# Pair interactions of a recommendation tower: eight steps put two pairs on the partitions and are summed by TensorE

**Trace summary.** The page is one execution under the profiler, slowest core; times in us unless marked ns, Lnnn a source line. Parts: engine busy times, 40 slices in busy tenths (PEclk is TensorE's granted clock), DMA queues, the critical chain, the costliest instruction groups (busy, mean ns, idle before and its releaser), DMA issues.

```text
span 79.4 us, 1401 instructions; the slowest of 8 cores (78.6 to 79.4 us)
## 1 busy us (share of the span) xinstructions
PE 69.5 (87%) x318; PEld 36.5 (46%) x318; DVE 60.7 (76%) x99; ACT 50.6 (64%) x385; POOL 59.0 (74%) x91
## 2 busy tenths in 40 slices
PE   2998897696899699999999799888999999896980
PEld 2394556273255234933344152313592464591950
DVE  0383662746899999769999999999989967995311
ACT  0000601203364569699999799999999999986310
POOL 4479998999899988999840699999999999940000
DMA  0949999999999999999999960000000000000000
GB/s 17 175 128 264 277 244 227 236 337 352 313 285 325 311 292 301 268 319 283 314 268 302 258 242 15 0 0 8 0 0 4 0 0 0 0 0 0 0 0 0
DMA packets 8649, 12.64 MB, mean 159 GB/s; under 512 B 2137, under 2 KB 2906, under 8 KB 8642
## 3 DMA queue, kind: packets, MB, share of 16 engines
q1 hardware_dynamic: 6834, 11.55, 51.2%
q0 software_dynamic: 768, 0.79, 4.5%
q10 hardware_dynamic: 1040, 0.23, 2.0%
HBM read 12.56 MB, written 0.00 MB: 158 GB/s over the span
## 4 chain that ended last, share of the span: by engine, by line
PE 36%; DVE 32%; issue 21%; ACT 7%; DVEq 1%; POOL 1%; POOLq 0%; ACTq 0%
DVE prod L459 20%; PE left L355 11%; PE left L396 11%; DVE z L472 10%; ACT prod L545 6%; PE left L362 6%; PE left L418 2%; PE left L345 1%; PE turned L369 1%; PE left L369 1%; PE turned L326 1%; DVE prod L436 1%; PE turned L338 1%; PE turned L426 1%; ACT x_stat L536 1%
## 5 line engine op out<-in xcount | busy, mean ns | idle before, releaser
L545 ACT ACTIVATE prod<-prod 128x64 f32<-128x64 f32 x180 | 43.4, 246 | 3.3 <-DVE prod L459 3.3
L459 DVE TENSOR_TENSOR prod<-left,rows 128x1024 f32<-128x1024 f32 (+3 forms) x36 | 37.0, 1038 | 3.4 <-PE left L396 2.7
L396 PE MATMUL left<-w,x_stat 64*128 64x512 f32 (+4 forms) x174 | 36.8, 503 | 2.3 <-DVE prod L459 0.7
L545 ACT ACTIVATION_READ_ACCUMULATOR prod<-prod 128x1 f32 x180 | 34.4, 191 | 0.0
L306 POOL TENSOR_TENSOR prod<-prod 128x192 f32<-128x192 f32 (+7 forms) x38 | 24.5, 666 | 5.3 <-DVE prod L459 3.8
L296 POOL DMA_INDIRECT rows<-in_tbl,ids_sb x24 | 22.9, 956 | 5.3 <-issue 4.0
L396 PEld LDWEIGHTS left<-w,x_stat 64*128 64x128 f32 x174 | 15.7, 185 | 16.6 <-issue 8.1
L472 DVE TENSOR_REDUCE z<-prod 128x10 f32<-128x640 f32 (+9 forms) x36 | 17.0, 478 | 0.0
L362 PE MATMUL left<-ident 128*128 128x256 f32 (+2 forms) x30 | 12.4, 497 | 1.6 <-POOL ident L286 1.5
L536 ACT COPY x_stat<-turned 128x128 f32<-128x128 f32 x16 | 4.0, 258 | 11.7 <-PE turned L326 10.6
L295 POOL MEMSET pause<- 128x470 f32 x21 | 10.7, 507 | 0.0
(11 more groups left out here) (34 smaller groups left out, 22.6 us busy)
## 6 DMA issues: line engine op xcount, KB each, us to landing
w<-in_W SPq DMA_DIRECT2D x30, 256.0 KB
whole<-in_tbl SPq DMA_DIRECT2D x8, 224.0 KB
w<-in_W_top SPq DMA_DIRECT2D x1, 1024.0 KB, 16.3
w<-in_W_top SPq DMA_DIRECT2D x1, 512.0 KB, 15.1
rows<-in_tbl,ids_sb POOLq DMA_INDIRECT x24, 6.9
whole<-in_tbl ACTq DMA_DIRECT2D x8, 26.0 KB
w<-in_W SPq DMA_DIRECT2D x1, 192.0 KB
w<-in_W SPq DMA_DIRECT2D x1, 64.0 KB
```

What stands on the lines that cost most here:

```text
L396: last = nc.tensor.matmul(left[:, s % RING, bank, k:k + count, :].rearrange("p n e -> p (n e)"), x, w[at, DIM * place:DIM * (place + count ...
L459: nc.vector.tensor_tensor(out.rearrange("p h n e -> p h (n e)"), factor.rearrange("p h n e -> p h (n e)"), fields.unsqueeze(1).broadcast_t ...
L545: last = nc.scalar.activation(terms, terms, ACT.Copy, accum_out=z[:, col:col + 1])
```

**Timings so far.**

- time, median of 3: 80.87 us (80.44 to 81.31)
- profiled execution, its own time: 81.24 us
- its span, slowest of 8 cores: 79.4 us (78.6 to 79.4)
- PE busy: 69.5 us (87%), 318 matmul instructions
- DVE busy: 60.7 us (76%), 99
- ACT busy: 50.6 us (64%), 385
- POOL busy: 59.0 us (74%), 91
- granted TensorE clock, all cores: 1.0
- DMA: 12.64 MB, done by about 48 us

**Task.**

```python
e = jnp.stack([tbl_0[ids[:, 0]], ..., tbl_31[ids[:, 31]]], axis=1)   # (1024, 32, 64)
idx_i, idx_j = np.triu_indices(32, k=1)                              # 496 pairs
left = jnp.einsum('bpd,pde->bpe', e[:, idx_i, :], W)                 # W: (496, 64, 64)
z = jnp.sum(left * e[:, idx_j, :], axis=-1)                          # (1024, 496)
h = jnp.concatenate([z, dense_ctx], axis=1)                          # (1024, 512)
h = jnp.maximum(h @ W_top1 + b_top1, 0.0)                            # W_top1: (512, 512)
h = jnp.maximum(h @ W_top2 + b_top2, 0.0)                            # W_top2: (512, 256)
y = h @ W_top3                                                       # (1024, 1)
```

**Change tried.** In eight full steps, the stationary matrix is a piece of W with two pairs (64x128) and the moving one the turned fields (64x128), so the product has two pairs times 64 elements on the partitions and the batch as columns. VectorE multiplies it with the turned second fields. TensorE then sums over the partitions with a matrix of ones, 32 columns wide, each matmul into one quadrant of 32 partitions of one PSUM bank; the bank is a finished tile of z, turned already, after all 64 matmuls. The adding is done for two steps at a time, three steps after the second of them. `W_top1` is loaded in pieces, its rows in the order of the features. GpSimd folds row steps of blocks 3 to 0 only, ScalarE sums more pairs of a row step in blocks 7 to 4, and the fills of blocks 7 to 4 are left out. Turned fields and z tiles use one PSUM bank, from the seventh turn until the adding is done, where they alternated between two.

```diff
-FOLD_BLOCK = 5
+COLUMN_FULL = ((7, 0), (6, 0), (5, 0), (4, 0), (3, 0), (3, 2), (2, 1), (1, 1))
+FOLD_BLOCK = 3
...
+QUADS, QUAD = 4, 32
+TILE_PIECES = PART // 2
+TILE = -1
+ADD_LAG = RING
 W_FIRST, W_CHUNK = (6,), 8
...
-FILL_BLOCKS = range(6, 11)
+FILL_BLOCKS = range(8, 11)
...
-    return 1 if block >= 10 else 3 if block > FOLD_BLOCK or number % 2 else 2
+    if block >= 10:
+        return 1
+    if block >= MOVED_BLOCK:
+        return 3
+    if block > FOLD_BLOCK:
+        return 5
+    return 3 if block or number % 2 else 2
...
-        self.fold = not self.near and block <= FOLD_BLOCK and not (block == 0 and j + 2 * BANK_PAIRS > FIELDS)
-        self.act = count if self.near else min(act_share(block, number), count if count > 2 else count // 2)
+        self.fold = not self.near and not column and block <= FOLD_BLOCK and not (block == 0 and j + 2 * BANK_PAIRS > FIELDS)
+        self.act = 0 if column else count if self.near else min(act_share(block, number), count if count > 2 else count // 2)
...
+    groups = [tuple(columns[n:n + 2]) for n in range(0, len(columns), 2)]
+    pieces, filled = [], [0, 0]
+    for group in groups:
+        first = 0 if filled[0] <= filled[1] else 1
+        those = []
+        for s, side in zip(group, (first, 1 - first)):
+            for n in range(steps[s].count // 2):
+                those += [Piece(s, bank, n, 2 * side + bank, *divmod(filled[side] + n, QUAD // 2)) for bank in range(2)]
+            filled[side] += steps[s].count // 2
+        pieces += sorted(those, key=lambda p: (p.tile, p.q, p.quad))
+    assert len(pieces) % TILE_PIECES == 0 and filled[0] == filled[1] and len(features) % PART == 0
...
-    few = step.count <= BANK_PAIRS // 2 and step.block < min(FILL_BLOCKS) + 2
-    return 256 if few or step.block in FILL_BLOCKS and s == first_step(step.block) else 0
+    if step.count <= BANK_PAIRS // 2 and step.block <= FOLD_BLOCK:
+        return 256
+    return 256 if step.block in FILL_BLOCKS and s == first_step(step.block) else 0
...
-            sp.dma_start(w1[:, :, :], W_top1.rearrange("(k p) n -> p k n", p=PART)).then_inc(w1_in, 16)
+            for tile, part, count, row in W1_LOADS:
+                sp.dma_start(w1[part:part + count, tile, :], W_top1[row:row + count, :]).then_inc(w1_in, 16)
...
+            def add_group(group):
+
+                pe.wait_ge(prod_ready, group[-1] + 1)
+                pe.wait_ge(adder_made, 2)
+                those = [p for p in PIECES if p.step in group]
+                for p in those:
+                    if p.tile and p is PIECES[TILE_PIECES * p.tile]:
+                        pe.wait_ge(tile_copied, p.tile)
+                    last = nc.tensor.matmul(zt_acc[QUAD * p.quad:QUAD * p.quad + QUAD, p.tile, :],
+                                            adder[:, QUAD - 2 - 2 * p.q:2 * QUAD - 2 - 2 * p.q],
+                                            prod[:, p.step % PROD_RING, p.bank, 2 * p.n:2 * p.n + 2, :]
+                                            .rearrange("p n b -> p (n b)"),
+                                            start=(p.q == 0), stop=(p.q == QUAD // 2 - 1), skip_group_check=True)
+                last.then_inc(added if group in ADDED_GROUPS else tile_ready, 1)
+
...
+                for group in GROUPS_OF_TWO:
+                    if group[-1] == s - ADD_LAG:
+                        add_group(group)
...
+                if step.column:
+                    for n in range(step.count // 2):
+                        for (bank, half, i, j, count), place in zip(step.pieces, step.places):
+                            await_w(place + 2 * n, 2)
+                            at = slice(DIM * half, DIM * half + DIM)
+                            last = nc.tensor.matmul(left[:, s % RING, bank, 2 * n:2 * n + 2, :].rearrange("p n b -> p (n b)"),
+                                                    w[at, DIM * (place + 2 * n):DIM * (place + 2 * n + 2)],
+                                                    x_stat[at, i // 2, :], start=True, stop=True)
...
+                if step.column:
+                    fields = x_stat[:, step.j // 2:(step.j + step.count) // 2, :].rearrange("p m b -> p (m b)")
...
+            nc.vector.memset(adder[:, :], 0.0).then_inc(adder_zeroed, 1)
+            dve.wait_ge(adder_zeroed, 1)
+            for h in range(2):
+                nc.vector.memset(adder[DIM * h:DIM * h + DIM, QUAD - 2 + h:QUAD - 1 + h], 1.0).then_inc(adder_made, 1)
...
+            def copy_tile(k):
+                act.wait_ge(tile_ready, k + 1)
+                nc.scalar.copy(zT[:, ZK + k, :], zt_acc[:, k, :]).then_inc(tile_copied, 1)
...
+                if s in ROW_STEPS:
+                    sum_first(s)
...
```

More of the change, by code:

```diff
@@ L1 @@
 from contextlib import ExitStack
+from typing import NamedTuple
 import concourse.bass as bass
@@ L67, with __init__, pairs_of_bank, column_of @@
 class Step:
-    def __init__(self, number, block, j, count, pieces, banks, fields):
-        self.block, self.j, self.count, self.pieces, self.banks, self.fields = block, j, count, pieces, banks, fields
+    def __init__(self, number, block, j, count, pieces, banks, fields, column):
+        self.number, self.block, self.j, self.count, self.pieces = number, block, j, count, pieces
+        self.banks, self.fields, self.column = banks, fields, column
         self.near = fields is not None
-        self.fold = not self.near and block <= FOLD_BLOCK and not (block == 0 and j + 2 * BANK_PAIRS > FIELDS)
-        self.act = count if self.near else min(act_share(block, number), count if count > 2 else count // 2)
+        self.fold = not self.near and not column and block <= FOLD_BLOCK and not (block == 0 and j + 2 * BANK_PAIRS > FIELDS)
+        self.act = 0 if column else count if self.near else min(act_share(block, number), count if count > 2 else count // 2)
         self.places = []
-    def column(self, bank, k):
+    def pairs_of_bank(self, bank):
         if self.near:
[L79 to L84, removed]
+            return [pair_row(f - 1, f) for f in self.fields]
+        return [pair_row(2 * self.block + bank, self.j + k) for k in range(self.count)]
+    def column_of(self, bank, k):
+        return FEATURES_OF_Z.index(self.pairs_of_bank(bank)[k])
 def near_step(number, block, blocks):
     fields = [2 * m + 1 for m in sorted(blocks)]
-    return Step(number, block, None, len(fields), [(0, 0, f - 1, f, 1) for f in fields], 1, fields)
+    return Step(number, block, None, len(fields), [(0, 0, f - 1, f, 1) for f in fields], 1, fields, False)
+class Piece(NamedTuple):
+    step: int
+    bank: int
+    n: int
+    quad: int
+    tile: int
+    q: int
 def plan():
@@ L101, in plan @@
             half = 1 if m == MOVED_BLOCK and n == 0 else 0
-            steps.append(Step(len(steps), m, j, count, [(0, half, 2 * m, j, count), (1, 1, 2 * m + 1, j, count)], 2, None))
+            steps.append(Step(len(steps), m, j, count, [(0, half, 2 * m, j, count), (1, 1, 2 * m + 1, j, count)], 2, None,
+                              (m, n) in COLUMN_FULL))
         if m == MOVED_BLOCK:
@@ L113, in plan @@
     assert sorted(halves[0] + halves[1]) == list(range(PAIRS))
-    return halves, steps
-HALVES, STEPS = plan()
+    turned = {row for step in steps if step.column for bank in range(2) for row in step.pairs_of_bank(bank)}
+    features = [row for row in range(FEATURES) if row not in turned]
+    columns = [step.number for step in steps if step.column]
+    groups = [tuple(columns[n:n + 2]) for n in range(0, len(columns), 2)]
[8 more added lines that the diff above has]
+        pieces += sorted(those, key=lambda p: (p.tile, p.q, p.quad))
@@ L118 @@
+    assert len(pieces) % TILE_PIECES == 0 and filled[0] == filled[1] and len(features) % PART == 0
+    assert all(a.tile <= b.tile for a, b in zip(pieces, pieces[1:]))
+    return halves, steps, features, pieces, groups
+HALVES, STEPS, FEATURES_OF_Z, PIECES, GROUPS_OF_TWO = plan()
 HALF_PAIRS = PAIRS // 2
 NSTEPS = len(STEPS)
-FOLDS = [s for s, step in enumerate(STEPS) if step.fold]
-DVE_SUMS = [s for s, step in enumerate(STEPS) if step.act < step.count]
+ROW_STEPS = [s for s, step in enumerate(STEPS) if not step.column]
@@ new lines, with w1_loads @@
+COLUMN_STEPS = [s for s, step in enumerate(STEPS) if step.column]
+FOLDS = [s for s in ROW_STEPS if STEPS[s].fold]
+DVE_SUMS = [s for s in ROW_STEPS if STEPS[s].act < STEPS[s].count]
+ZT = len(PIECES) // TILE_PIECES
+LAST_PIECES = [PIECES[TILE_PIECES * (k + 1) - 1] for k in range(ZT)]
+ADDED_GROUPS = [g for g in GROUPS_OF_TWO if not any(p.step in g for p in LAST_PIECES)]
+ZK = len(FEATURES_OF_Z) // PART
+assert ZT + ZK == KT
+def w1_loads():
+    loads, place = [], {}
+    for at, row in enumerate(FEATURES_OF_Z):
+        place[row] = divmod(at, PART)
+    for p in PIECES:
+        rows = STEPS[p.step].pairs_of_bank(p.bank)[2 * p.n:2 * p.n + 2]
+        for h, row in enumerate(rows):
+            place[row] = (ZK + p.tile, QUAD * p.quad + 2 * p.q + h)
+    for row in range(FEATURES):
```

(128 more changed lines are left out.)

15 lines of the change are left out of this document (9 added, 6 removed).

**Effect.** The kernel now needs 2.8% more time.

| | before | after |
|---|---|---|
| median | 80.66 us (80.39 to 81.31) | 83.11 us |
| ratio of the undisturbed runs | | 1.028 (1.018 to 1.038) |
| span of the profiled execution | 79.4 us | 81.1 us |
| PE busy, matmul instructions | 69.5 us, 318 | 70.4 us, 533 |
| DVE busy | 60.7 us | 58.1 us |

The change is slower by 2.8%. Of its four executions, one at 85.02 us is left out of the ratio, as one core had a lower granted clock there (0.959). VectorE, ScalarE and GpSimd all have less to do, and TensorE's busy time has hardly grown. The first view is the spans by core of the changed kernel: the two dies differ, at the same granted clock.

The account below looks back on a forecast made before the run. The prediction took VectorE to set the pace from about 35 to 70 us, with ScalarE nearly full and ending last. Sum: 80.9 - 2.4 (VectorE) - 1.0 (ScalarE) + 2.0 (TensorE) = 79.5 us, range 77.4 to 82.4 us.

Parts of the forecast that it names:

- VectorE sets the pace from 35 to 70 us: In blocks 3 to 1 a full step comes every 1.36 us, of which VectorE's multiply is 1.21 us.
- VectorE saves 2.4 us: Two unfolded reduces (blocks 7, 6) 1.3 us, smaller row steps there 0.6, six folded ones 0.9, less 0.4 in blocks 5, 4.
- ScalarE's tail gets 1 us shorter: ScalarE, which ends last, loses about nine pairs of sums net, more in blocks 3 to 1: 1 us off.
- TensorE's work grows by 5.5 us: Over eight changed steps, products add 0.8 us and adding 7.2 us; four fills of 0.63 us go.
- Two us of it show: Of TensorE's net 5.5 us, coming in lumps of two steps' adding against some 0.3 us slack per step, 2 us shows.
- The way to the other side: Quadrants hardly overlap, each adding lump takes 4 us, starving VectorE some 1.5 us: 83 us; chance of slower 0.30.

**Why the prediction was wrong.**

**The outcome.** Forecast were 79.5 us, 1.7% below the 80.87 us known then; measured were 83.11 us against 80.66 us. The 39 steps are counted from 0 here; the changed ones are 11, 13, 16, 19, 22, 24, 26 and 31. The main cause is that completions of TensorE reach the other engines up to 2.5 us late on the four cores of one die, in the stretch where GpSimd still gathers and the DMA engines are full: from step 12 to 16 these cores take 5.5 to 7.4 us, those of the other die 4.9 us, and their spans are 80.1 to 81.1 us. The prediction put nothing for this. The second cause is that the kernel without this delay gains next to nothing: cores 4 to 7 take 78.5 to 79.6 us, where all took 78.6 to 79.4 us before.

**VectorE sets the pace from 35 to 70 us: wrong past 56 us.** In the kernel before, the chain of waits was TensorE's alone from 56.3 to 65.9 us on one core, and GpSimd's folds' from 43.6 to 66.0 us on another. In the changed kernel TensorE sets the pace from 49.8 to 65.5 us.

**VectorE saves 2.4 us: near in sum, not in its terms.** The prediction priced two long reduces and smaller ones in their blocks at 1.9 us, and six folded ones, less what two blocks without a fold give back, at 0.5 us. Up to step 16, with the long ones gone, a core without late completions is 2.1 us ahead (5.0 + 4.9 against 5.4 + 6.6 us). From step 16 to 26, where four of the folded ones are gone, it gains nothing (12.1 to 12.2 against 12.0 us).

**ScalarE's tail gets 1 us shorter: wrong.** The prediction took it off for about nine pairs fewer. From step 35 to the end 12.2 us became 11.9 us. The last steps are those of block 0, whose shares the change leaves alone.

**TensorE's work grows by 5.5 us: mis-sized.** The adding was put at 7.2 us for eight steps and took 4.0 us, 1.01 us for two steps. It was less even than the 0.6 us a step that the prediction gave for four quadrants that overlap fully. A product in the new form was put 0.1 us above a row step and took 0.1 to 0.2 us less than one (0.89 to 0.95 against 1.06 us). With four fills of 0.63 us gone, TensorE's work grows by under 1 us. On the adding, the Trainium skill (TensorEngine Tiling (Array Packing), When to Use Tiling) says that a stationary matrix with 32 free columns allows four tiles side by side in the columns. The trace agrees: 32 such instructions took 1.01 us, 0.032 us each, and eight full ones 1.16 us, 0.145 us each.

**Two us of it show: nearly the right number, for half the reason.** The stretch from step 26 to 35 took 2.5 us longer. With the adding in it left out it took 12.1 us in place of 13.4 us, so the adding is 1.3 us of that. The other 1.2 us are TensorE's own rate, which the prediction left out: from the product of step 26 to that of step 35 TensorE takes 12.5 us before and 12.3 us with the adding left out, and there a faster VectorE has nothing to win. It only uses up TensorE's lead sooner: 1.6 us at step 26 before, 0.3 us after. The sum took the saving on VectorE as if VectorE bound the kernel to the end. That the 2 us came near is luck.

**The way to the other side: not this one.** The prediction gave the slower outcome to quadrants that don't overlap. They overlap; the time went elsewhere, and no term of the sum stood for it. That its 83 us is the measured time is luck.

**What sets off the late completions.** Seen in the runs: with the gathers paused, they come only in kernels with the short TensorE instructions, on one die of a run, the same one in all runs of a chip as far as the chip is on record, and between 33 and 41 us. With `W_top1` loaded in one transfer they stayed (82.73 us); with the small loads put into the kernel before there were none (81.04 against 81.39 us). With the row products of eight steps cut into 16 instructions each in the kernel before, they cost three cores 0.3, 0.5 and 0.3 us, the first of them ahead of any load of instructions that the kernel before doesn't have. Without the early adding they cost 0.3 to 1.5 us, with it 0.4 to 2.5 us in three kernels, so the products are enough, and what the adding does to them isn't shown.

Shown is that gathers can hold up completions of TensorE on one die. With all but one of the pauses between them taken out the time is 109.46 us: fields turned at 14.07 us are copied by ScalarE at 37.26 us, where on the other die 0.3 us lie between the two. Full DMA engines alone didn't do it there: behind the last gather, with a DMA share of 0.94, the copies again follow 0.3 to 0.5 us after the turn. Left open is whether the gathers with their pauses are what makes the completions of the changed kernel up to 2.5 us late, which is likely but which no run without gathers shows; why it takes short instructions there; and why one die has it.

**What to carry to other kernels.**

Work taken off an engine pays only in the stretches where that engine sets the pace. Find in the chain of waits where the pace changes hands and carry the sum through it, with the lead that the next engine has at that point. Compare the cores and dies before the engines: a difference between dies at equal clocks is a cost of its own, and the slowest core is the time. In these runs many short TensorE instructions weren't free while gathers were under way, though their own time was small (1.01 us for 32), and taking out the pauses between the gathers cost 26.7 us.

**What the runs showed of the hardware.**

- A completion of TensorE can reach the waiting engine 2.5 us late while its instructions are recorded as done. The idle time then stands at the waiting engine (1.21, 2.08 and 2.32 us at VectorE), and, as "issue", at TensorE when it waits for that engine in turn (1.60 us).
- Gathers of GpSimd issued every 1.21 us, without pauses, hold up completions of TensorE on one die by up to 24.7 us; these cores took 102.5 to 105.0 us, two of the other die 78.8 and 79.4 us. Once the gathers were over, a DMA share of 0.94 no longer held them up.
- On the die with the late completions the trace lacks many semaphore events (620 to 785 of about 1,250 DMA landings a core in the kernel before), while none of the packets is missing.
- Matmuls into four quadrants overlap in full: 0.032 us an instruction of 128 columns, fp32, against 0.145 us for a full-height one.
- Cores can go to a granted clock of 0.8125 in pairs while the rest of their die stays at 1.0. It came at about 38 us on cores 4 and 5 and stayed; steps 12 to 35 then took 3.4 us more, and the end 1.1 us more, than on cores 6 and 7. All four executions with the later adding left out had such cores, and one of the four of the same kernel with all of the adding. Nothing had been left out before 50 us, so what brought it on isn't known.
